# The row stage of a transformer tower rewritten: residual sums on GpSimd, batches overlapped, normalizing split between VectorE and ScalarE, a second norm taken from the first one's variance

**Profile.** One profiled execution on the slowest core, in us unless ns is written; L12 is line 12 of the kernel. 1 busy time (PEld: TensorE's weight loads), 2 busy tenths in 40 slices (PEclk: granted clock), 3 DMA queues, 4 the chain that ended last, 5 costly groups with the idle time before them and its releaser, 6 DMA issues. The chain is left out here.

```text
span 4744.4 us, 58770 instructions
## 1 busy us (share of the span) xinstructions
PE 3626.4 (76%) x15458; PEld 2176.6 (46%) x15459; DVE 2393.0 (50%) x6866; ACT 1302.8 (27%) x2567; POOL 1170.3 (25%) x2162
## 2 busy tenths in 40 slices
PE   7788888887579689995795694798479569388757
PEld 5355555555334445553344362224234346256434
DVE  0599999995466211113462223574566311387232
ACT  2333333332135211111452112363235112111211
POOL 0388888884011000000210101100011010166000
PEclk9788888888789799996897796799689789699878
DMA  2333333331122010000320501220121030100000
GB/s 89 98 72 72 72 72 72 72 72 27 35 85 64 4 40 20 20 0 26 98 64 4 177 31 44 84 57 14 45 84 55 22 123 21 36 0 1 19 20 18
DMA packets 116691, 240.58 MB, mean 51 GB/s; under 512 B 18195, under 2 KB 83093, under 8 KB 111893
## 3 DMA queue, kind: packets, MB, share of 16 engines
q1 hardware_dynamic: 95556, 200.71, 15.8%
q10 hardware_dynamic: 17874, 29.40, 1.7%
q0 software_dynamic: 3072, 8.39, 0.5%
HBM read 194.41 MB, written 42.21 MB: 50 GB/s over the span
## 5 line engine op out<-in xcount | busy, mean ns | idle before, releaser
L1263 DVE TENSOR_REDUCE sm_MX<-sm_at 128x1 f32<-128x512 f32 (+3 forms) x784 | 488.3, 655 | 229.6 <-PE sm_at L1142 160.6
L582 PEld LDWEIGHTS cell_so<-cell_SQ,cell_ident 128*128 128x128 f32 x2048 | 428.7, 221 | 135.8 <-issue 111.0
L582 PE MATMUL cell_so<-cell_SQ,cell_ident 128*128 128x128 f32 x2048 | 479.9, 396 | 5.3 <-POOL cell_SQ L694 5.3
L594 PE MATMUL cell_kb<-KN,cell_sel 128*128 128x512 f32 x512 | 345.3, 763 | 181.5 <-DVE cell_T L625 177.1
L672 ACT ACTIVATE cell_S<-cell_T 128x128 f32<-128x128 f32 x1024 | 284.3, 278 | 643.2 <-DVE cell_T L632 639.6
L703 POOL TENSOR_TENSOR cell_BS<-cell_S,BT 128x128 f32<-128x128 f32 x1024 | 415.7, 406 | 179.5 <-ACT cell_S L672 118.8
L1245 ACT ACTIVATE sm_EX<-sm_bt 128x1024 f32<-128x1024 f32 (+2 forms) x416 | 372.0, 922 | 270.0 <-PE sm_bt L1161 196.4
L1591 PE MATMUL ex_first<-XT,ex_w 128*128 x896 | 407.4, 599 | 24.8 <-DMA ex_w<-in_e_w 14.2
L1138 PE MATMUL sm_at<-sm_KS,sm_QS 96*128 96x512 bf16 (+3 forms) x1024 | 305.1, 349 | 127.4 <-DMA sm_KS<-split_k 99.5
L890 POOL TENSOR_TENSOR hd_parts<-hd_R,hd_parts 128x512 bf16<-128x512 f32 x64 | 74.1, 1158 | 1092.3 <-ACT hd_parts L916 1092.3
L632 DVE TENSOR_TENSOR cell_T<-cell_BS,cell_T 128x128 f32<-128x128 f32 x1024 | 297.6, 291 | 21.9 <-POOL cell_BS L703 4.2
(11 more groups left out here) (346 smaller groups left out, 5403.7 us busy)
## 6 DMA issues: line engine op xcount, KB each, us to landing
cell_QB<-queries SPq DMA_DIRECT2D x64, 512.0 KB, 7.7
Y<-queries SPq DMA_DIRECT2D x64, 512.0 KB, 8.5
sp_w<-in_e_w ACTq DMA_DIRECT2D x28, 1024.0 KB, 8.6
split_q<-hd_parts SPq DMA_DIRECT2D x96, 128.0 KB
split_k<-hd_parts SPq DMA_DIRECT2D x96, 128.0 KB
sm_QS<-split_q SPq DMA_DIRECT2D x64, 192.0 KB
sm_KS<-split_k SPq DMA_DIRECT2D x64, 192.0 KB
ex_w<-in_e_w SPq DMA_DIRECT2D x12, 768.0 KB, 6.7
```

Of the source, the lines that this page charges most:

```text
L582: mm = pe.matmul(so3, ident[:], SQ[(i - 1) % 2][:, :, :, j], start=(j == 0), stop=(j == HD - 1))
L594: pe.matmul(kb[g % 4][:], sel[i % 2][:], KN[:, 2 * pp:2 * pp + 2, :], start=True, stop=True).then_inc(kb_ready, 1)
L1263: dve.tensor_reduce(MX[hg % 2][:, qt, heads[0]:heads[-1] + 1], at[(NA * hg + i) % 2][:, 0:len(heads) * n] .rearrange("p (h k) -> p h k", k=n),
```

**Old kernel.**

- median of three runs: 4747.4 us (4746.4 to 4748.04)
- the profiled execution: its time, its span: 4746.11 us, 4744.4 us
- TensorE matmuls busy: 3626.4 us (76%)
- VectorE busy: 2393.0 us (50%)
- ScalarE busy: 1302.8 us (27%)
- GpSimd busy: 1170.3 us (25%)
- mean granted TensorE clock: 0.863
- the 8 transposes of one batch in a row stage: 1.96 to 1.97 us
- a ScalarE copy of one turned 128x512 half in a row stage: 0.54 us without weights, 0.63 us with
- reciprocal 128x4 on VectorE: 0.18 us

**Task.**

```python
def _layernorm(x, axis=-1, eps=1e-05):
    m = jnp.mean(x, axis=axis, keepdims=True)
    v = jnp.var(x, axis=axis, keepdims=True)
    return (x - m) / jnp.sqrt(v + eps)
...
    h = _L0_tok_ref(x, ...)
    h = _layernorm(h + _L0_attn_ref(h, ...), axis=-1)
    h = _layernorm(h + _L0_ffn_ref(h, ...), axis=-1)     # inside: RMS norm (g1), attention, sum, RMS norm (g2), experts
    h = _layernorm(h + _L1_attn_ref(h, ...), axis=-1)
    h = _layernorm(h + _L1_ffn_ref(h, ...), axis=-1)
    h = _layernorm(h + _L2_attn_ref(h, ...), axis=-1)
    h = _layernorm(h + _L2_ffn_ref(h, ...), axis=-1)     # inside: layer norm, attention, sum, layer norm, experts
    h = _layernorm(h + _L3_attn_ref(h, ...), axis=-1)    # inside: layer norm, attention, sum, layer norm, dense layers
    h = _layernorm(h + _L3_ffn_ref(h, ...), axis=-1)
    return h
```

**Modification.** The stage is written anew, with its four batches unrolled.

- GpSimd adds H to Y, in place in Y, for batches 1 to 3 from the start of the stage; VectorE does batch 0.
- VectorE measures batch i+1 (statistics and their aggregation) before it inverts and scales batch i, so that the square root of ScalarE has time in between. The small tensors have a place for every tile.
- With one norm, VectorE scales two tiles of a batch and ScalarE the other two, as an activation with scale 1/sd and, where the mean is subtracted, bias -mean/sd. With two norms, VectorE writes the first norm of all four tiles to H and ScalarE the second norm of all four to XN. The second norm is not measured: its factor is 1/sqrt(v(1 + eps2) + eps1 eps2), from the variance v of the sum.
- The results go straight to H, to XN or to the caller's rows, and the sum stays in Y, so the copies back on ScalarE and GpSimd go away, and so do R and S.
- VectorE's first operation no longer waits for the loads of the identity and the weights; TensorE and ScalarE wait for them where they use them. The last half of the turned rows is copied out by VectorE.
- The last call stores each batch from H, all four stores in flight without a wait between them.

```diff
--- before.py
+++ after.py
+    EPS = {"ln": 1e-5, "rms": 1.1920928955078125e-07}
+    own_mean = post == "ln" or second == "ln"
+    raw_square = post == "add" and second == "rms"
+    scales = []
+    if post == "ln":
+        scales.append((1.0, EPS["ln"]))
+        if second:
+            scales.append((1.0 + EPS[second], EPS["ln"] * EPS[second]))
+    elif second:
+        scales.append((1.0, EPS[second]))
+    NS = len(scales)
+    both = NS == 2
...
-        R = [s.sb(f"R{i}", [P, TB, D]) for i in range(2)]
-        S = [s.sb(f"S{i}", [P, TB, D]) for i in range(2)]
-        XN = [s.sb(f"XN{i}", [P, TB, D]) for i in range(2)] if second else R
-        stats = s.sb("stats", [P, TB, 6])
-        mv = s.sb("mv", [P, TB, 2])
-        ms = s.sb("ms", [P, TB])
-        sd = s.sb("sd", [P, TB])
-        rstd = s.sb("rstd", [P, TB])
+        XN = None
+        if second and rows is None:
+            XN = [s.sb(f"XN{i}", [P, TB, D]) for i in range(2)]
+        stats = s.sb("stats", [P, NT, 6])
+        mv = s.sb("mv", [P, NT, 2])
+        ms = s.sb("ms", [P, NT])
+        sd = s.sb("sd", [P, NT, 2])
+        rs = s.sb("rs", [P, NT, 2])
+        nb = s.sb("nb", [P, NT, 2])
...
+        def tiles(i):
+            return slice(TB * i, TB * (i + 1))
+        def normed(i, j):
+            if not second:
+                return H[:, TB * i + j, :]
+            return XN[i % 2][:, j, :] if rows is None else rows[:, TB * i + j, :]
+        per_act = TB if both else TB // 2 if NS else 0
+        per_dve = TB if both else TB // 2 if NS else 0
+        def wait_scaled(eng, i):
+            if NS:
+                eng.wait_ge(dve_scaled, per_dve * (i + 1))
+                eng.wait_ge(act_scaled, per_act * (i + 1))
...
                 if out is not None:
-                    sp.sem_inc(out_free, 2)
                     for i in range(B):
-                        sp.wait_ge(r_ready, i + 1)
-                        sp.dma_start(out[i].rearrange("(j p) d -> p j d", p=P), R[i % 2][:]).then_inc(stored, 16)
-                        sp.wait_ge(stored, 16 * (i + 1))
-                        sp.sem_inc(out_free, 1)
+                        wait_scaled(sp, i)
+                        sp.dma_start(out[i].rearrange("(j p) d -> p j d", p=P), H[:, tiles(i), :]).then_inc(stored, 16)
+                    sp.wait_ge(stored, 16 * B)
+            @block.gpsimd
+            def _(pool):
+                if post:
+                    for i in range(1, B):
+                        pool.tensor_tensor(Y[:, tiles(i), :], H[:, tiles(i), :], Y[:, tiles(i), :], ALU.add) \
+                            .then_inc(added, 1)
...
-                    if post:
-                        plain = post == "add" or not norms
-                        dst = R[f] if plain else S[f]
-                        if plain:
-                            r_free()
-                        c.inc(dve.tensor_tensor(dst[:], H[:, ds(TB * i, TB), :], Y[:, ds(TB * i, TB), :], ALU.add))
-                        c.wait(dve)
-                        if post == "ln":
-                            norm(0, "ln", S[f], R[f], r_free)
-                        dve.sem_inc(r_ready, 1)
+                def measure(i):
+                    if i == 0:
+                        dve.tensor_tensor(Y[:, tiles(0), :], H[:, tiles(0), :], Y[:, tiles(0), :], ALU.add) \
+                            .then_inc(first_added, 1)
+                        dve.wait_ge(first_added, 1)
                     else:
-                        r_free()
-                        dve.tensor_copy(R[f][:], H[:, ds(TB * i, TB), :]).then_inc(r_ready, 1)
-                        dve.wait_ge(r_ready, i + 1)
-                    if second:
-                        norm(NV - 1, second, R[f], XN[f], xn_free)
-                    dve.sem_inc(xn_ready, 1)
-                with dve.Fori(0, B // 2) as i2:
-                    for f in range(2):
-                        rows_of(2 * i2 + f, f)
+                        dve.wait_ge(added, i)
+                    for t in range(TB * i, TB * (i + 1)):
+                        dve.bn_stats(stats[:, t, :], Y[:, t, :]).then_inc(stats_done, 1)
+                    dve.wait_ge(stats_done, TB * (i + 1))
+                    for t in range(TB * i, TB * (i + 1)):
+                        dve.bn_aggr(mv[:, t, :], stats[:, t, :]).then_inc(aggr_done, 1)
+                    if raw_square:
+                        dve.wait_ge(aggr_done, TB * (i + 1))
+                        for t in range(TB * i, TB * (i + 1)):
+                            dve.tensor_scalar(ms[:, t:t + 1], mv[:, t, 0:1], mv[:, t, 0:1], mv[:, t, 1:2],
+                                              ALU.mult, ALU.add).then_inc(square_ready, 1)
+                def invert(i):
+                    dve.wait_ge(sd_ready, NS * (i + 1))
+                    dve.reciprocal(rs[:, tiles(i), 0:NS], sd[:, tiles(i), 0:NS]).then_inc(rs_ready, 1)
+                    dve.wait_ge(rs_ready, i + 1)
+                    if own_mean:
+                        k = NS - 1
+                        for t in range(TB * i, TB * (i + 1)):
+                            dve.tensor_scalar(nb[:, t, k:k + 1], rs[:, t, k:k + 1], mv[:, t, 0:1], -1.0,
+                                              ALU.mult, ALU.mult).then_inc(nb_ready, 1)
+                def scale(i):
+                    if not both and second and rows is None and i >= 2:
+                        dve.wait_ge(turned, i - 1)
+                    for j in range(per_dve):
+                        t = TB * i + j
+                        dst = H[:, t, :] if both else normed(i, j)
+                        if raw_square:
+                            ins = dve.tensor_scalar(dst, Y[:, t, :], rs[:, t, 0:1], None, ALU.mult)
+                        else:
+                            ins = dve.tensor_scalar(dst, Y[:, t, :], mv[:, t, 0:1], rs[:, t, 0:1],
+                                                    ALU.subtract, ALU.mult)
+                        ins.then_inc(dve_scaled, 1)
+                for k, (_, eps) in enumerate(scales):
+                    dve.memset(epsc[:, k:k + 1], eps).then_inc(eps_ready, 1)
+                if NS:
+                    measure(0)
+                    for i in range(B):
+                        if i + 1 < B:
+                            measure(i + 1)
+                        invert(i)
+                        scale(i)
+                if XT is not None:
+                    k = KC - 1
+                    dve.wait_ge(loaded, 16 * n_load)
+                    dve.wait_ge(turned, B)
+                    src, dst = tp[(B - 1) % 2][:, k, :], XT[:, k, T * (B - 1):T * B]
+                    if w is None:
+                        dve.tensor_copy(dst, src).then_inc(dve_copied, 1)
+                    elif b is None:
+                        dve.tensor_scalar(dst, src, wb[:, 0, k:k + 1], None, ALU.mult).then_inc(dve_copied, 1)
+                    else:
+                        dve.tensor_scalar(dst, src, wb[:, 0, k:k + 1], wb[:, 1, k:k + 1], ALU.mult, ALU.add) \
+                            .then_inc(dve_copied, 1)
...
+                    if raw_square:
+                        act.wait_ge(square_ready, TB * (i + 1))
+                    else:
+                        act.wait_ge(aggr_done, TB * (i + 1))
+                    src = ms[:, tiles(i)] if raw_square else mv[:, tiles(i), 1]
+                    for k, (by, _) in enumerate(scales):
+                        act.activation(sd[:, tiles(i), k], src, ACT.Sqrt, bias=epsc[:, k:k + 1], scale=by) \
+                            .then_inc(sd_ready, 1)
+                def scale(i):
+                    if own_mean:
+                        act.wait_ge(nb_ready, TB * (i + 1))
+                    act.wait_ge(rs_ready, i + 1)
+                    if second and rows is None and i >= 2:
+                        act.wait_ge(turned, i - 1)
+                    k = NS - 1
+                    for j in range(TB - per_act, TB):
+                        t = TB * i + j
+                        shift = {"bias": nb[:, t, k:k + 1]} if own_mean else {}
+                        act.activation(normed(i, j), Y[:, t, :], ACT.Identity, scale=rs[:, t, k:k + 1], **shift) \
+                            .then_inc(act_scaled, 1)
+                def take_turned(i):
+                    if XT is None:
+                        return
+                    act.wait_ge(turned, i + 1)
+                    for k in range(KC if i < B - 1 else KC - 1):
+                        affine = {} if w is None else {"scale": wb[:, 0, k:k + 1]}
+                        if b is not None:
+                            affine["bias"] = wb[:, 1, k:k + 1]
+                        act.activation(XT[:, k, T * i:T * (i + 1)], tp[i % 2][:, k, :], ACT.Identity, **affine) \
+                            .then_inc(act_copied, 1)
+                if NS:
+                    act.wait_ge(eps_ready, NS)
+                    roots(0)
+                if w is not None:
+                    act.wait_ge(loaded, 16 * n_load)
```

(96 more changed lines are left out.)

**Effect.** Change in run time: -3.0%.

The changed kernel takes 4606.26 us (median of four runs, 4601.89 to 4613.72) against 4747.65 us before: a ratio of 0.9704, 95% interval 0.9687 to 0.9721, about 141 us less.

A forecast was written before the change was run, and what follows sets the result against it. VectorE stays the limit, with row-stage calls of 17 and 20 us. Three gains of 25 us, seven of 10.6, about 10 in the last call and 1 in the first make 160 us; less a little, 4590 us, range 4568 to 4615.

The forecast's parts named there:

- The main cause: Row stage: load waits, three of four 1.23 us sums, root wait, half the scaling and the second measuring leave VectorE.
- The step that failed: Row stage: VectorE's first sum, statistics and aggregation take 3.2 us; GpSimd's sums, 2.3 us each, end before VectorE wants them.
- The allowance that the prediction made for shared memory: Row stage: "a little" off the 160 us gain for semaphore delays and slower work where GpSimd and VectorE share memory.
- A second term: End of a row-stage call: transposes and one copy of the last batch add about 3 us.
- The other terms: VectorE's chain: three measures about 2.0 us each, four inversions about 0.5, scaling 4 x 0.7 or 4 x 1.4 us.
- The sample of calls: Row stage before: one call with one norm, 25.7 us plus 1.9 us load wait, stood for seven gaining 10.6 us each.
- The halves handed to ScalarE: Row stage: half of the scaling leaves VectorE, which keeps 4 x 0.7 us with one norm, 4 x 1.4 with two.
- The rival: Matmuls: shorter TensorE rests lower the clock from 0.863 to about 0.82, costing 180 us, near 4770 us; chance slower 0.02.

**Why the prediction was right, and where 16 us of it went.**

**The main cause, as predicted: VectorE's chain in the row stage got shorter.** In the first call with two norms VectorE's last scaling ended 42.1 us into the call before and 18.8 us after; in calls with one norm that normalize the sum and keep it, 24.4 to 24.6 us and 15.9 us. Eleven calls with a sum went from 365.1 to 229.0 us, which is nearly all of the 135.8 us by which the profiled span fell; all that lies between the calls moved by 1.4 us. The forecast was 4590 us, from gains of 25 us in a call with two norms and 10.6 us in one with one norm. Measured: 4606.26 us, 22 us and 8.0 to 11.2 us.

**What carried it.** Each part put back alone in the changed kernel (4606.26 us):

| put back | kernel, us | more, us |
|---|---|---|
| second norm measured instead of taken from the first variance | 4639.96 | 33.7 |
| no measuring of the next batch ahead of the scaling | 4637.93 | 31.7 |
| all four sums on VectorE | 4625.3 | 19.0 |
| VectorE waits for the loads | 4616.15 | 9.9 |
| all scaling of one norm on VectorE | 4608.66 | 2.4 (within the spread) |

These add up to 97 of 141 us. The rest was not isolated by a run: no run put back the copies of the kept rows, the hardware loop or the waits between the stores of the last call. Part of it is seen in the traces: before, VectorE idled 1.5 us in a call with one norm between scaling and the next sum (loop instructions, waits for the copies of the rows), which the changed call doesn't have. Part is that two pieces stand in for each other: with GpSimd's sums in place, putting back the wait for the identity's load costs nothing, since VectorE would have waited for GpSimd anyway.

**The step that failed: that GpSimd's sums run beside VectorE's work for nothing.** The prediction had VectorE sum, measure and aggregate batch 0 in 3.2 us while GpSimd adds the other batches. It took 5.3 us in all eleven calls, since VectorE's first sum, 1.22 us alone, took 3.37 us. The two lines of the changed kernel that show it:

```profile
4426.42 7.92 POOL L219 TENSOR_TENSOR Y<-H,Y 128x1024 f32<-128x1024 f32 x3 [142.10 <-POOLq L1572]
...
4426.47 3.37 DVE L226 TENSOR_TENSOR Y<-H,Y 128x1024 f32<-128x1024 f32 x1
```

GpSimd (POOL) starts 0.05 us earlier, its first sum lasts 2.34 us, and VectorE's (DVE) lasts about that and its own time. With all sums on VectorE, in the same form, each took 1.2 us, so it is GpSimd and not the operand or the place. Eleven times 2.15 us is 24 us, more than the 16 us by which the forecast was short; the account of the other terms is below. The Trainium skill, page "SBUF — State Buffer", section "Who interferes with whom", has this rule: VectorE and GpSimd share a pair of ports, whoever comes first holds it for the whole instruction, and a VectorE instruction with two SBUF inputs contends with a GpSimd instruction that reads SBUF. The trace agrees: the rule would give 2.34 - 0.05 + 1.22 = 3.51 us, and 3.37 was measured. The allowance that the prediction made for shared memory, "a little", was about 3 us where 24 were due.

**Moving the sums was worth half of what it took off VectorE, and starting GpSimd later did not help.** Three sums of 1.23 us left VectorE in each call, 40 us in all; putting them back cost 19 us. When GpSimd waited for VectorE's first sum, that sum fell to 1.23 us, but the scaling of batch 0 then took 2.63 us for two tiles instead of 0.72, and the kernel took 4613.12 us: no gain. The price moved, as tensor_scalar is held back too. The Trainium skill, in the same section of "SBUF — State Buffer", names `tensor_scalar` among the instructions that can take the shared ports, and the 2.31 us of one 128x256 scaling, 0.41 us alone, agrees. So the three sums on GpSimd and the one on VectorE ran one after another, 8.0 us in the changed kernel and 8.3 us with GpSimd started later, and in none of these traces did batch 0's first scaling end before the last of them had, whatever was saved ahead of it.

**A second term was too small: the end of a call.** The prediction had VectorE as the limit throughout and gave the transposes and one copy of the last batch 3 us. After VectorE's last scaling it took 3.9 to 4.5 us in a call with one norm and 4.8 to 5.1 us in one with two, 14 us more than forecast over the ten calls that turn rows. ScalarE stands in this path. In the first call with two norms:

```profile
1233.81 1.38 DVE L262 TENSOR_SCALAR H<-Y,rows_mv,rows_rs 128x256 f32<-128x256 f32 x4
1233.90 1.24 ACT L322 ACTIVATE XT<-rows_tp,rows_wb 128x512 f32<-128x512 f32 x2
...
1235.04 2.06 ACT L311 ACTIVATE rows_XN<-Y,rows_nb,rows_rs 128x256 f32<-128x256 f32 x4
...
1237.20 1.94 PE L351 MATMUL rows_tp<-rows_ident,rows_XN 128*128 128x128 f32 x8 [1.17 <-issue]
```

VectorE is done with the last batch at 1235.19, ScalarE (ACT) begins it only behind its copies of turned rows (the second line), and TensorE (PE) begins to turn it 0.1 us after ScalarE is done. With all scaling of the calls with one norm on VectorE their end took 3.0 to 3.3 us.

**The other terms.** Measuring a batch took 1.75 us, not 2.0; inverting, with the small products for ScalarE's bias, 0.7 us, not 0.5; the scaling 0.73 and 1.38 us as forecast; GpSimd's sum 2.34 us as estimated from a wider one. Together these left the rest of VectorE's chain 0.2 us shorter a call than forecast (in the call with the weights g2, where the square of the mean is added to the variance, 0.7 us longer). The sample of calls helped more: the forecast took a call with one norm as 27.6 us before, and the three after a plain sum had been 29.3 to 31.6 us. So the forecast counted 160 us of gain in the calls where 136.5 came. That the time was off by only 16 us is in part luck: the medians lie 5.6 us further apart than the two profiled executions.

**The halves handed to ScalarE gave next to nothing.** The prediction took half of the scaling off VectorE. Four 128x1 instructions (the small products for ScalarE's bias) take 0.5 us of VectorE's time so that ScalarE can take two tiles, which saves VectorE 0.65 us, and ScalarE's part lengthens the end of the call: with all of this scaling on VectorE the kernel took 4608.66 us, within the spread. ScalarE's table load of 1.28 us moved from the start of a call into the path of the first root, but measuring batch 1 covers nearly all of it: VectorE waited 0.2 us there at most. The Trainium skill, page "ScalarE: Activation LUTs", section "What ACT_TABLE_LOAD costs", gives about 1283 ns for such a load; the trace agrees.

**The rival did not come.** The prediction's way to a slower kernel had the granted clock of TensorE fall to 0.82 because the rests between large stages get shorter. The mean granted clock was 0.863 before and 0.874 after, and the matmuls were busy 3623.8 us against 3626.4.

**What to carry to other kernels.**

Work moved to GpSimd is free only beside VectorE instructions that it doesn't hold up: put the GpSimd block beside statistics, reciprocals or small scalars, and count a whole GpSimd instruction as a wait for every sum or scaling that meets it. A single-engine chain is shortened most by taking a dependent pass out (here the second norm, 34 us) and by putting the next batch's independent work into the wait for another engine (32 us); handing over half of an elementwise pass must pay for the small operands that the other engine needs, and for the last batch, which then waits for both engines: follow that batch through every engine to the end of the stage. When a start is made earlier, look which other wait ends there: removing one of two waits that run side by side gains nothing.

**What the runs showed of the hardware that was not expected.**

- A sum or a wide scaling on VectorE and a sum on GpSimd exclude each other, instruction by instruction. A 128x1024 float32 sum on VectorE took 3.37 us beside one on GpSimd and 1.22 us alone; GpSimd's next took 3.3 us instead of 2.34.
- It is not all of VectorE's work. Beside a running GpSimd sum, four bn_stats took 1.37 to 1.41 us, as ever, and four bn_aggr 0.38 us; four 128x1 tensor_scalar took 0.58 us, with and without GpSimd. A 128x256 tensor_scalar was held for up to 1.9 us, until 0.15 us after the GpSimd sum had ended.
- The load of ScalarE's root table was started only after the semaphore wait that stands ahead of the root (5.4 us into a call, at the end of the first aggregation), where the kernel before began it 1.9 to 3.1 us into the call, right after the loads that ScalarE waited for first. In the call with g2 it began at 6.2 us.
